# Crossbar DMA transposes for 16 layer-normalised tiles, issued by ScalarE, in place of TensorE transposes

### What does this kernel compute?

```python
# x: (2, 8192, 4096) float32
x = x + s4_conv(layernorm(x))        # long causal convolution along the last axis, plus D * input
x = x + ffn(layernorm(x))
x = x + attention(layernorm(x))      # sequence length 2: 32 query heads, 8 key/value heads of 128
x = x + ffn(layernorm(x))            # the same FFN again

def ffn(x):                          # xf: rows x 4096
    routing = softmax(xf @ gate_w.T)                  # 8 experts
    in_scale, out_scale = routing @ in_channel_scale, routing @ out_channel_scale
    return xf * in_scale @ sign(weight).T * out_scale + bias
```

### What was edited?

The sixteen tiles normalised by halves (`normalise_half`) are transposed by crossbar DMAs that ScalarE issues right after each half's normalisation. TensorE's batches for them and VectorE's copies go. `rows_to_columns` gives the two views of half a tile, the rows in `lnb` and the blocks of 128 columns in `act`. The tile whose `act` region lies under the `rh` buffer sends both halves after its second. VectorE's pair difference and the routing matmuls of those tiles wait for the DMAs' semaphores. The counts of the remaining TensorE transposes are renumbered.

```diff
@@ -757,19 +757,27 @@
                     in_=bass.AP(g.r_scr, (i * 8 + 4 * h) * 65536, [[512, 128], [65536, 4], [1, 512]])
                     ).then_inc(landed, 16)
 
-    def normalise_half(w, o, ph, h, landed, count, done):
-        e.wait_ge(g.s_tp, 4 * (w - 1) + 2 * h + 2)
+    def normalise_half(w, o, ph, h, landed, count, done, dst):
+        if w == 40:
+            e.wait_ge(g.s_tp, 64)
+        e.wait_ge(g.s_tr[h], 16 * w)
         e.wait_ge(landed, 16 * count)
         e.activation(g.lnb[:, h * 2048:(h + 1) * 2048], g.rh[ph][:], AF.Identity,
                      bias=g.lnst[:, o + 4:o + 5], scale=g.lnst[:, o + 3:o + 4]).then_inc(done, 1)
         e.wait_ge(done, count)
+        over_rows = w in (39, 47)
+        for half in ((0, 1) if over_rows and h else () if over_rows else (h,)):
+            to, rows = rows_to_columns(g, dst, half)
+            e.dma_start_transpose(out=to, in_=rows).then_inc(g.s_tr[half], 16)
 
     def normalise_quarter(w, o, q, rq, sems, done):
         c = q % 4
-        if c % 2 == 0:
+        if c % 2 == 0 and w == 0:
+            e.wait_ge(g.s_tr[c // 2], 16 * 40)
+        elif c % 2 == 0:
             e.wait_ge(g.s_tp, 4 * (w - 1) + c + 2)
         e.wait_ge(sems[q % 2], 16 * (q // 2 + 1))
-        rows = g.lnc if 16 <= w < 24 else g.lnb
+        rows = g.lnc if 8 <= w < 16 else g.lnb
         e.activation(rows[:, c * 1024:(c + 1) * 1024], rq[q % 2][:], AF.Identity,
                      bias=g.lnst[:, o + 4:o + 5], scale=g.lnst[:, o + 3:o + 4]).then_inc(done, 1)
 
...
@@ -782,14 +790,7 @@
                     if h == 0:
                         rstd(g.s_var3, t + 1, 8 * t, g.lnst)
                     k = 2 * t + h + 1
-                    if t == 0:
-                        e.wait_ge(g.s_tr[h], 16 * 32)
-                        e.wait_ge(g.s_rh1, 16 * k)
-                        e.activation(g.lnb[:, h * 2048:(h + 1) * 2048], g.rh[0][:], AF.Identity,
-                                     bias=g.lnst[:, 4:5], scale=g.lnst[:, 3:4]).then_inc(g.s_lh1, 1)
-                        e.wait_ge(g.s_lh1, k)
-                    else:
-                        normalise_half(t, 8 * t, 0, h, g.s_rh1, k, g.s_lh1)
+                    normalise_half(32 + t, 8 * t, 0, h, g.s_rh1, k, g.s_lh1, g.act[t])
                     if k < 16:
                         load_half(0, k // 2, k % 2, g.s_rh1)
 
...
@@ -870,20 +871,20 @@
                     rstd(g.s_var4, var4_count(j), 8 * j, g.lnst)
                     for c in range(4):
                         q = 4 * j + c
-                        normalise_quarter(16 + j, 8 * j, q, g.rq2, g.s_rq2, g.s_lq2)
+                        normalise_quarter(8 + j, 8 * j, q, g.rq2, g.s_rq2, g.s_lq2)
                         if q + 2 < 32:
                             e.wait_ge(g.s_lq2, q + 1)
                             s2, P2 = tile2((q + 2) // 4)
                             load_quarter(q + 2, 1, 2 * P2 + s2, g.rq2, g.s_rq2)
                 if off in (1, 3):
-                    evict_t(4 * (16 + j) + off, g.act[region2(j)], off, TB2[off % 2])
+                    evict_t(4 * (8 + j) + off, g.act[region2(j)], off, TB2[off % 2])
             else:
                 for h in range(2):
                     if off == -30 + 16 * h:
                         if h == 0:
                             rstd(g.s_var4, var4_count(j), 8 * j, g.lnst)
                         k = 2 * (j - 8) + h + 1
-                        normalise_half(16 + j, 8 * j, 1, h, g.s_rh2, k, g.s_lh2)
+                        normalise_half(32 + j, 8 * j, 1, h, g.s_rh2, k, g.s_lh2, g.act[region2(j)])
                         if k < 16:
                             s2, P2 = tile2(8 + k // 2)
                             load_half(1, 2 * P2 + s2, k % 2, g.s_rh2)
...
@@ -1125,15 +1126,16 @@
         epilogue_parts(units, n, M0, lo, hi)
 
     def pair_difference(q):
-        e.wait_ge(g.s_te[0], 2 * (2 * q + 2))
-        e.wait_ge(g.s_te[1], 2 * (2 * q + 2))
+        for k in range(2):
+            if q < 4:
+                e.wait_ge(g.s_tr[k], 16 * (34 + 2 * q))
+            else:
+                e.wait_ge(g.s_te[k], 2 * (2 * q - 6))
         e.tensor_sub(g.act[2 * q][:], g.act[2 * q + 1][:], g.act[2 * q][:]).then_inc(g.s_df, 1)
 
     def first_half_piece(H):
         for t in range(8):
             off = H - end1(t)
-            if 0 <= off <= 3:
-                evict_t(4 * t + off, g.act[t], off, TB1[off % 2])
             if off == 6 and t % 2 == 1:
                 pair_difference(t // 2)
 
...
@@ -1164,18 +1166,18 @@
         if p >= 2:
             for i in (4 + 2 * p, 5 + 2 * p):
                 for b in range(4):
-                    evict_t(4 * i + b, g.act[i], b, TB1[b % 2])
+                    evict_t(4 * (i - 8) + b, g.act[i], b, TB1[b % 2])
         if p >= 2:
             pair_difference(p + 2)
     epilogue_parts(U, len(U) - 1, 0, 0, 8)
     for i in range(12, 16):
         for b in range(4):
-            evict_t(4 * i + b, g.act[i], b, TB1[b % 2])
+            evict_t(4 * (i - 8) + b, g.act[i], b, TB1[b % 2])
         if i % 2 == 1:
             pair_difference(i // 2)
 
     e.wait_ge(g.s_ke, 32)
-    e.wait_ge(g.s_tp, 4 * 16)
+    e.wait_ge(g.s_tp, 32)
     n_fin = Tally()
 
     def finish_head(kv, col):
...
@@ -1241,8 +1243,8 @@
         for j in range(NI):
             off = H - end2(j)
             z = g.act[region2(j)]
-            if off in (0, 2) or (j >= 8 and off in (1, 3)):
-                evict_t(4 * (16 + j) + off, z, off, (TB2 if j < 8 else TB1)[off % 2])
+            if j < 8 and off in (0, 2):
+                evict_t(4 * (8 + j) + off, z, off, TB2[off % 2])
             if off == 6:
                 route_max(16 + j)
             if off == 8:
...
@@ -1425,21 +1427,15 @@
             e.wait_ge(g.s_te[n % 2], n // 2)
         for k in range(8):
             c = 8 * b + k
-            rows = g.lnc if 16 <= w < 24 else g.lnb
+            rows = g.lnc if 8 <= w < 16 else g.lnb
             mm = e.transpose(bfv(g, bank, 128 * k, 128), rows[:, c * 128:(c + 1) * 128], g.ident_sb[:])
         mm.then_inc(g.s_tp, 1)
 
-    def first_half_piece(H, n):
-        for t in range(8):
-            off = H - end1(t)
-            if 0 <= off <= 3:
-                if t == 0 and off < 2:
-                    e.wait_ge(g.s_ep, bank_chunk(U, n + 1, TB1[off]))
-                transpose_batch(t, off, g.s_lh1, 2 * t + 2, TB1[off % 2])
-
     def end_transposes(i):
         for b in range(4):
-            transpose_batch(i, b, g.s_lq1, 4 * (i - 8) + 2 * (b // 2) + 2, TB1[b % 2])
+            if i == 8 and b < 2:
+                e.wait_ge(g.s_ep, bank_chunk(U, len(U), TB1[b]))
+            transpose_batch(i - 8, b, g.s_lq1, 4 * (i - 8) + 2 * (b // 2) + 2, TB1[b % 2])
 
     e.wait_ge(g.s_ce, 128)
     e.wait_ge(g.s_im, 112)
...
@@ -1455,9 +1451,6 @@
             for u, i in enumerate(tiles):
                 ffn_part(M + u, 0, m, g.act[i], banks[u], m % RING, tiles[0] % 8 == 0,
                          g.s_wf1 if i % 8 == 7 else None)
-                if second and og < 7:
-                    first_half_piece(H, n)
-                    H += 1
             if n == 0:
                 if gr == 0:
                     in_scales(14, 14, range(4))
...
@@ -1555,16 +1548,15 @@
                         e.wait_ge(g.s_ep, bank_chunk_of_proj[TB2[off]])
                     if j == 4 and off < 2:
                         e.wait_ge(g.s_oe, 128 + off + 1)
-                    transpose_batch(16 + j, off, g.s_lq2, 4 * j + 2 * (off // 2) + 2, TB2[off % 2])
-                else:
-                    e.wait_ge(g.s_rT, kk)
-                    e.wait_ge(g.s_im, 8 * kk)
-                    transpose_batch(16 + j, off, g.s_lh2, 2 * (j - 8) + 2, TB1[off % 2])
+                    transpose_batch(8 + j, off, g.s_lq2, 4 * j + 2 * (off // 2) + 2, TB2[off % 2])
             if off == 5:
                 if j == 0:
                     e.wait_ge(g.s_ep, bank_chunk_of_proj[LG])
-                e.wait_ge(g.s_te[0], 2 * (16 + j) + 2)
-                e.wait_ge(g.s_te[1], 2 * (16 + j) + 2)
+                for k in range(2):
+                    if j < 8:
+                        e.wait_ge(g.s_te[k], 2 * (8 + j) + 2)
+                    else:
+                        e.wait_ge(g.s_tr[k], 16 * (33 + j))
                 e.wait_ge(g.s_rT, kk)
                 for c in range(CH):
                     mm = e.matmul(PB[LG][:, 0:8], z[:, c * 128:(c + 1) * 128],
...
@@ -1613,8 +1605,8 @@
                         second_piece(H)
                         H += 1
                         if H == 52:
-                            e.wait_ge(g.s_te[0], 2 * (16 + 3) + 2)
-                            e.wait_ge(g.s_te[1], 2 * (16 + 3) + 2)
+                            e.wait_ge(g.s_te[0], 2 * (8 + 3) + 2)
+                            e.wait_ge(g.s_te[1], 2 * (8 + 3) + 2)
                             e.wait_ge(g.s_rT, 18)
                             osc_next(V[0], [0, 0], TB2)
         else:
```

### Where does the old version spend its time?

The page is one execution under the profiler, slowest core; times in us unless marked ns, Lnnn a source line. Parts: engine busy times, 40 slices in busy tenths (PEclk is TensorE's granted clock), DMA queues, the critical chain, the costliest instruction groups (busy, mean ns, idle before and its releaser), DMA issues.

```text
span 4154.2 us, 55942 instructions; the slowest of 8 cores (4137.7 to 4154.2 us)
## 1 busy us (share of the span) xinstructions
PE 3907.3 (94%) x20216; PEld 1803.7 (43%) x20216; DVE 1599.6 (39%) x2533; ACT 1110.4 (27%) x1160; POOL 234.8 (6%) x449
## 2 busy tenths in 40 slices
PE   5999989999999996999999999999767899999999
PEld 3555534444444443444444444444323344444444
DVE  5666633433444343002222245445434334423222
ACT  3444433333334333000000000000133434332331
POOL 0000000000000000000000100000000000000000
PEclk9999989999999998999999999999888999999999
DMA  5888765677778766444444476776653767766674
GB/s 145 205 203 198 190 135 122 149 148 164 169 194 195 160 170 170 81 76 75 73 76 75 78 151 150 171 186 147 176 153 101 182 162 183 162 146 146 148 167 107
DMA packets 368556, 611.62 MB, mean 147 GB/s; under 512 B 158050, under 2 KB 158370, under 8 KB 366242
## 3 DMA queue, kind: packets, MB, share of 16 engines
q0 software_dynamic: 62736, 226.78, 33.5%
q1 hardware_dynamic: 271250, 314.15, 26.2%
q10 hardware_dynamic: 34304, 67.12, 5.1%
HBM read 666.91 MB, written 134.23 MB: 193 GB/s over the span
## 4 chain that ended last, share of the span: by engine, by line
PE 86%; DMA 8%; DVE 2%; ACT 2%; issue 2%; ACTq 0%; SPq 0%; DVEq 0%; POOLq 0%
PE PB L1414 40%; PE PB L1492 18%; PE PB L1382 11%; PE PB L1606 9%; DMA rq<-r_scr 2%; PE PB L1360 2%; DMA rh<-r_scr 2%; DMA rch<-r_scr 2%; PE PB L1402 1%; DMA r_scr<-rch 1%; PE PB L1429 1%; PE PB L1625 1%; ACT lnc L773 1%; DMA ring<-wffn_pk 1%; DVE rch L1228 0%
## 5 line engine op out<-in xcount | busy, mean ns | idle before, releaser
L1414 PE MATMUL PB<-ring,act 128*128 128x512 bf16 x8192 | 1835.8, 383 | 34.5 <-ACT osc L736 13.4
L1414 PEld LDWEIGHTS PB<-ring,act 128*128 128x128 bf16 x8192 | 788.1, 98 | 999.5 <-issue 98.6
L1492 PE MATMUL PB<-act,wa 128*128 128x512 bf16 x3584 | 785.1, 381 | 3.6 <-DVE act L1130 3.6
L1492 PEld LDWEIGHTS PB<-act,wa 128*128 128x128 bf16 x3584 | 352.0, 98 | 429.7 <-issue 11.3
L1382 PE MATMUL PB<-ttoep,lnT 128*128 128x512 bf16 (+3 forms) x2304 | 470.8, 363 | 3.1 <-ACT ttoep L709 3.1
L1606 PE MATMUL PB<-ring,act 128*128 128x512 bf16 x2048 | 456.0, 383 | 6.2 <-DVE rch L1228 6.0
L1102 DVE TENSOR_TENSOR PB<-PB,osc 128x512 f32<-128x512 f32 x256 | 177.5, 693 | 626.3 <-PE PB L1414 626.2
L1382 PEld LDWEIGHTS PB<-ttoep,lnT 128*128 128x128 bf16 x2304 | 219.0, 98 | 248.4 <-issue 8.6
L723 ACT ACTIVATE ring<-ring 128x2048 bf16<-128x2048 bf16 x128 | 242.3, 1913 | 252.0 <-DMA ring<-wffn_pk 245.6
L1606 PEld LDWEIGHTS PB<-ring,act 128*128 128x128 bf16 x2048 | 199.8, 99 | 246.5 <-issue 15.7
L732 ACT ACTIVATE ring<-ring 128x2048 bf16<-128x2048 bf16 x128 | 242.2, 1913 | 234.6 <-DMA ring<-wffn_pk 226.3
(11 more groups left out here) (142 smaller groups left out, 1943.9 us busy)
## 6 DMA issues: line engine op xcount, KB each, us to landing
ring<-wffn_pk POOLq DMA_DIRECT2D x256, 512.0 KB, 9.1
rch<-r_scr SPq DMA_DIRECT2D x384, 256.0 KB, 4.2
r_scr<-rch SPq DMA_DIRECT2D x256, 256.0 KB, 4.4
wa<-wqkv_pk POOLq DMA_DIRECT2D x112, 512.0 KB, 5.3
xb<-x_in SPq DMA_DIRECT2D x16, 2048.0 KB, 12.6
r_scr<-xb SPq DMA_DIRECT2D x128, 256.0 KB, 3.6
rh<-r_scr ACTq DMA_DIRECT2D x32, 1024.0 KB, 7.1
rq<-r_scr ACTq DMA_DIRECT2D x64, 512.0 KB, 4.3
```

Of the source, the lines that this page charges most:

```text
L1414: mm = e.matmul(PB[b][:], z[:, c * 128:(c + 1) * 128], g.ring[k][:, cc * 512:(cc + 1) * 512], start=(c == 0), stop=(c == CH - 1))
L1492: mm = e.matmul(PB[a_order(h, hp) % 6][:], g.wa[a_slot(n)][:, cc * 128:(cc + 1) * 128], mov, start=(c == 0), stop=(c == CH - 1))
```

### What were the times without the change?

| | before |
| --- | --- |
| time, median of 3 | 4161.92 us |
| time of the profiled execution | 4156.04 us |
| span of its slowest core | 4154.2 us |
| TensorE matmul busy | 3907.3 us (94%), 20216 instructions |
| VectorE busy | 1599.6 us (39%) |
| ScalarE busy | 1110.4 us (27%) |
| mean granted TensorE clock, 8 cores | 0.974 to 0.976 of full speed |
| DMA moved | 611.62 MB, mean 147 GB/s |
| TensorE share of the chain that ended last | 86% |

### What happened to the run time?

The kernel now needs 2.9% more time.

The kernel becomes slower: the ratio of its time to the time before is 1.0293, with a 95% interval from 1.0245 to 1.0341. Its executions took 4272.7, 4281.7 and 4302.9 us against a median of 4163.7 us before, so about 120 us more where about 21 us less had been forecast. In some executions the cores of one die or of both show a lower clock; they are left out, here and in every median, which leaves one experiment (ScalarE's copies) with a single time.

A forecast was written before the change was run, and what follows sets the result against it. The prediction took TensorE to set the pace: 28.8 us saved on it, less 6 to 8 us of new stalls, left a gain of about 21 us, so 4141 us, with 4128 to 4160 us holding it 8 times in 10.

The forecast's parts named there:

- That removing 64 batches of 0.45 us gives 28.8 us on the path: On TensorE between groups of dense matmuls: dropping 64 transpose batches saves 28.8 us, nearly all on the path setting the end.
- That a transfer costs ScalarE 2.2 us of issue and it has the room: On ScalarE: 32 issues of about 2.2 us add about 70 us over some 850 us; it was busy 155 of 400.
- That a transfer occupies the DMA engines for 2 to 3 us and adds 0.1 to their share: On the DMA engines: two transfers in every 45 us, each an estimated 2 to 3 us, add about 0.1 to 0.71.
- That a landing of 4.5 to 7 us reaches the routing matmuls in time: At the router's matmuls: they come some 13 us after the second half is normalised, so a 4.5 to 7 us landing fits.
- That new stalls cost 6 to 8 us: Loads queued behind transfers on ScalarE arrive late, delaying its evictions and signs, then TensorE: 6 to 8 us of new stalls.
- The way in which the prediction said that it could end on the other side: DMA engines saturate; 16 tiles each cost TensorE 2.5 us waiting, 40 us in all: 4173 us; chance of slower 0.12.

### Why was the prediction wrong?

The forecast was a gain of about 21 us; the kernel lost 2.9%, about 120 us. The main cause: a crossbar transfer that meets a burst of eight weight loads holds the engine that issues it for 8 to 28 us on the slowest core (up to 41 us on another), or holds the next load on its queue, and slows the DMA engines for everybody; and here the issuer is ScalarE, which has to take the sign of each weight tile before TensorE can use it. TensorE's idle time ahead of the FFN matmuls went from 34.5 to 150.7 us. With plain copies of the same bytes at the same place, which leave the tiles untransposed, the kernel took 4138.1 us. That the crossbar transfer's form is the cost, and that holding ScalarE is a large part of it, is shown by exchanging one thing at a time. That the long issues come from the bursts rests on when they occur: no run took the bursts away.

- **That removing 64 batches of 0.45 us gives 28.8 us on the path: right.** With ScalarE copying the rows and no transfer at all, so without any transposition of these tiles, the kernel took 4131.7 us, in a single time, against 4165.2 us.
- **That a transfer costs ScalarE 2.2 us of issue and it has the room: this step failed.** The room is there: 32 copies of 1.9 us in the issues' place cost nothing that shows. But the 2.2 us came from the convolution stage, where the DMA engines were 0.81 busy too (100 to 590 us) but no transfer ran beside a weight load. In the FFNs the 32 issues took 212.5 us, 6.6 us each in the mean and 28.2 us at most, and an engine works in order, so the signs behind a held issue are late by all of it. With the same transfers issued by SyncE the kernel took 4208.9 us: ScalarE instead of SyncE as the issuer cost about 84 us, give or take 20.
- **That a transfer occupies the DMA engines for 2 to 3 us and adds 0.1 to their share: mis-sized by a factor of two.** ScalarE's queue took 9.4% of 4301.0 us of all sixteen engines, against 5.3% of 4129.9 us with no transfer there, which is 185 us or 5.8 us for each of 32. The 2 to 3 us do hold where nothing is met: by its short packets a transfer took 2.9 us of the engines in the convolution stage, 3.4 us in the first FFN and 7.6 us in the second, where seven of sixteen began in or just behind a burst and not four (4.3 to 7.6 us on the eight cores). Where one met a burst, 0.53 MB held the engines for 32 of 40 us and the weights landed after 51.7 us. The mean share from 3220 to 3780 us rose by 0.13, from 0.71 to 0.84, not far from the 0.1 forecast, but the rate fell from 164 to 150 GB/s: the mean does not show the stretches in which all stood. Such transfers are "as fast as regular DMAs", says the Trainium skill ("Advanced Engine Details and Errata", section "X-Bar Transpose (TRN2)"). The landing of 4.5 us in the convolution stage is in keeping with that, though no plain copy of this size ran there. Beside the weight loads it does not hold here: the same bytes took 1.2 us of the engines and landed in 5.8 us (median) as a plain copy, and took 5.8 us and landed in 7.8 us by the crossbar.
- **That a landing of 4.5 to 7 us reaches the routing matmuls in time: failed once on the slowest core.** One transfer landed 47.9 us after its issue began, and the routing matmuls waited 16.8 us for it; no such wait was there before.
- **That new stalls cost 6 to 8 us: wrong by a factor of over fourteen**, at 116.2 us more idle time ahead of the FFN matmuls. The kernel with ScalarE's copies and no transfer was some 150 us faster than the changed one (4131.7 and 4281.7 us), so this idle time is most of what the transfers cost. The way in which the prediction said that it could end on the other side (saturated DMA engines, late signs and out-scales) is what happened, but it was priced at 40 us of waiting, and the way led through the transfers' share of the DMA engines and not through an issue that is held.
- **Short packets are about half of it.** With plain copies of the same bytes in runs of 256 bytes, untransposed, the kernel took 4206.9 us, and ScalarE was held up to 17 us at a time, mostly by the load behind a copy; with runs of 4 KB it took 4138.1 us and by the crossbar about 4282 us.
- **Where the transfers lie matters, as far as it was tried.** With those of the first FFN moved to places meant to lie between the bursts, the stage got back 15 of the 36 us lost. On the slowest core the single issues of 16 to 19 us fell to 6.7 us at most; on four of the eight cores one or two transfers still met a burst and took 13.4 to 26.6 us to issue. The second FFN, with seven of sixteen transfers in or just behind a burst, lost more (79.4 us more idle time ahead of its matmuls) than the first with four (36.8 us).

The Trainium skill has the rule for the issuer ("DMA: Bandwidth & Descriptors", section "Issuing engines are not separate DMA queues"): starting DMAs on several engines at once saves only the sequencer's time for starting them, "which is usually small relative to the DMA itself". The first part agrees with the run in which SyncE issued, where the transfers landed no sooner in the median (9.4 against 7.8 us) and after 39.8 us at most. The second does not hold for a transfer of 2080 packets in a busy stretch: the longest issue took 28.2 of the 32.9 us to its landing, and which engine was held made some 84 us.

Left open: why a crossbar packet of 256 bytes occupies an engine for so much longer beside a burst (344 ns each from 3480 to 3520 us) than in the convolution stage (23 ns). SyncE as the issuer together with moved places wasn't tried, nor were places that keep clear of every burst on every core.

### What carries over to other kernels?

Take the price of a transfer from a stretch with the traffic in which it will run: the convolution stage had the same transfers and a high DMA share, but none of the eightfold bursts. Before a DMA of many short packets goes on a compute engine's stream, ask what stands behind it in order; its issue, or that of the next DMA behind it, can last nearly as long as the transfer needs to land (28.2 of 32.9 us here), and that is a stall of everything that engine feeds. If it must be there, keep it clear of the bursts of the other queues on every core, or put it on an engine with slack. Neither alone made the change pay here (4244.1 and 4208.9 us).

### What was not expected of the hardware?

- A plain DMA of 512 KB in 4 KB runs was issued in 0.47 us in the median and 0.71 us at most, beside the same bursts; one of 2048 runs of 256 bytes in 0.60 us or in up to 17.1 us; a plain load issued behind it was held for 17.4 us, where no such load of the kernel before took over 0.42 us.
- 0.53 MB on the queue of a crossbar transfer, beside weight loads, held sixteen engines for 32 of 40 us, with all queues together at 23 to 35 GB/s for half of that time, and TensorE, busy 23.4 of 50 us there, was granted a mean of 0.73 of full speed.
